# Cross-attention on one core: one ring of three PSUM banks for maxima products and turns, and maxima products spread singly over a pair of key tiles

### Which function is being tuned?

```python
q = rope((ln(x) @ ca_wq + ca_bq).reshape(B, 256, 16, 8) * 8 ** -0.5)
k = rope((y @ ca_wk + ca_bk).reshape(B, 1601, 16, 8))
v = (y @ ca_wv + ca_bv).reshape(B, 1601, 16, 8)
p = softmax(einsum('blhd,bmhd->bhlm', q, k), axis=-1)
x = x + einsum('bhlm,bmhd->blhd', p, v).reshape(B, 256, 128) @ ca_wo + ca_bo
```

### What does the change do?

`mb` (two banks) and `pX` (one bank) become `ring`, three banks that all their users take in turn, in the order of the list `RING`; a user waits until the one three places before it has been read. In a full pair, the five maxima products stood as two, two and one (before the first scores, before the second scores, behind the values); now one stands at each of five places. The values product is cut into its two key tiles, with one maxima product ahead of each and one behind the last. The turns move from the end of a pair to between the first and second scores. On ScalarE the copy of a turn moves from between the two exponentials of the next pair to behind both of its own pair, and the four copies of the turned queries move into pair 5. VectorE's normalization and output addition move to the ends of their pairs.

```diff
-    ITEMS_AT = [(2, 2, 1)] * 6 + [(2, 0, 0)]
+    MAXIMA_AT = [(1, 1, 1, 1, 1)] * 6 + [(1, 1, 0, 0, 0)]
...
-        mb = [ctx.enter_context(nc.psum_tensor(f"{name}_mb{i}", [P, 512], F32)) for i in range(2)]
+        ring = [ctx.enter_context(nc.psum_tensor(f"{name}_ring{i}", [P, 512], F32)) for i in range(NRING)]
         pO = ctx.enter_context(nc.psum_tensor(f"{name}_pO", [P, 512], F32))
-        pX = ctx.enter_context(nc.psum_tensor(f"{name}_pX", [P, 512], F32))
...
+            def take(use):
+                i = AT_RING[use]
+                if i >= NRING:
+                    before = RING[i - NRING]
+                    if before[0] in BY_DVE:
+                        pe.wait_ge(r_dve, DVE_DONE[before])
+                    else:
+                        pe.wait_ge(r_act, ACT_DONE[before])
+                return bank(use)
...
-                    if at >= 2:
-                        pe.wait_ge(m_red, at - 1)
-                    nc.tensor.matmul(mb[m % 2][:, 0:CH], QM[:, t % 2, j, qt * P:(qt + 1) * P],
+                    to = take(("M", t, m))
+                    nc.tensor.matmul(to[:, 0:CH], QM[:, t % 2, j, qt * P:(qt + 1) * P],
...
                 for kp in range(KP):
                     nt, nk = (s, kp + 1) if kp + 1 < KP else (s + 1, 0)
-                    max_items(s + 2, items_of(kp, 0))
-                    if kp == 1 and closes:
-                        turn_output(s - 1)
-                    if kp == 2 and closes:
-                        project_output(s - 1)
-                    if live:
+                    maxima_products(s + 2, maxima_at(kp, 0))
+                    if s >= 0:
                         key_scores(nt, nk, 0)
-                    if kp == 0 and s >= 1:
-                        turn_values(s - 1)
-                    max_items(s + 2, items_of(kp, 1))
-                    if live:
-                        key_scores(nt, nk, 1)
-                        values(s, kp)
-                    max_items(s + 2, items_of(kp, 2))
+                    maxima_products(s + 2, maxima_at(kp, 1))
                     if kp == 0:
                         turn_queries(s + 1, "S")
                     if 1 <= kp <= 4:
                         turn_keys(s + 3, kp - 1)
                     if kp == 5:
                         turn_queries(s + 3, "Q")
+                    if kp == 2 and closes(s):
+                        turn_output(s - 1)
+                    if s >= 0:
+                        key_scores(nt, nk, 1)
+                    maxima_products(s + 2, maxima_at(kp, 2))
+                    values(s, kp, 0)
+                    maxima_products(s + 2, maxima_at(kp, 3))
+                    values(s, kp, 1)
+                    maxima_products(s + 2, maxima_at(kp, 4))
+                    if kp == 0 and s >= 1:
+                        turn_values(s - 1)
+                    if kp == 3 and closes(s):
+                        project_output(s - 1)
...
                     probabilities(s, kp, 0)
                     if kp == 0 and s >= 1:
                         values_copy(s - 1)
-                    if kp == 1:
+                    probabilities(s, kp, 1)
+                    if kp == 0:
                         shifted_copy(s + 1)
-                    if 2 <= kp <= 5:
-                        keys_copy(s + 3, kp - 2)
-                    probabilities(s, kp, 1)
-                    if kp == 1 and s >= 1 and (s - 1) % G1 == G1 - 1:
+                    if 1 <= kp <= 4:
+                        keys_copy(s + 3, kp - 1)
+                    if kp == 5:
+                        queries_copy(s + 3)
+                    if kp == 2 and closes(s):
                         output_copy(s - 1)
-                queries_copy(s + 3)
```

More of the change, by code:

```diff
@@ L1433, in kw @@
         return LAST if kt == KT - 1 else P
[L1437 to L1451, removed]
@@ L1452, in cross_attention, with maxima_at @@
-    PX_AT = {u: i for i, u in enumerate(PX_ORDER)}
-    BY_DVE = ("O", "P")
-    ITEMS_AT = [(2, 2, 1)] * 6 + [(2, 0, 0)]
-    def items_of(kp, place):
-        first = sum(sum(x) for x in ITEMS_AT[:kp]) + sum(ITEMS_AT[kp][:place])
-        return range(first, first + ITEMS_AT[kp][place])
+    MAXIMA_AT = [(1, 1, 1, 1, 1)] * 6 + [(1, 1, 0, 0, 0)]
+    def maxima_at(kp, place):
+        first = sum(sum(n) for n in MAXIMA_AT[:kp]) + sum(MAXIMA_AT[kp][:place])
+        return range(first, first + MAXIMA_AT[kp][place])
@@ new lines, in closes @@
+    def closes(s):
+        return s >= 1 and (s - 1) % G1 == G1 - 1
+    RING = []
+    for s in range(-3, TASKS):
+        for kp in range(KP):
+            for place in range(5):
+                if 0 <= s + 2 < TASKS:
+                    RING += [("M", s + 2, m) for m in maxima_at(kp, place)]
+                if place == 1 and kp == 0 and 0 <= s + 1:
+                    RING += [("S", s + 1)] * (s + 1 < TASKS)
+                if place == 1 and 1 <= kp <= 4 and s + 3 < TASKS:
+                    RING.append(("K", s + 3, kp - 1))
+                if place == 1 and kp == 5 and s + 3 < TASKS:
+                    RING.append(("Q", s + 3))
+                if place == 4 and kp == 0 and s >= 1:
+                    RING.append(("O", s - 1))
+                if place == 1 and kp == 2 and closes(s):
+                    RING.append(("A", s - 1))
+                if place == 4 and kp == 3 and closes(s):
+                    RING.append(("P", s - 1))
@@ L1460, in cross_attention @@
+    RING += [("O", TASKS - 1), ("A", TASKS - 1), ("P", TASKS - 1)]
+    AT_RING = {u: i for i, u in enumerate(RING)}
+    BY_DVE = ("M", "O", "P")
+    DVE_DONE = {u: sum(v[0] in BY_DVE for v in RING[:i + 1]) for i, u in enumerate(RING)}
+    ACT_DONE = {u: i + 1 - DVE_DONE[u] for i, u in enumerate(RING)}
+    NRING = 3
     with ExitStack() as ctx:
@@ L1488, in cross_attention @@
                 nc, ctx, name, xs, *norm, w, b, consts["rope"], identf, q_hi, q_lo, None,
-                [st[0][:, 0:512], st[0][:, 512:1024], st[1][:, 0:512], st[1][:, 512:1024]], [mb[0], mb[1], pO])
+                [st[0][:, 0:512], st[0][:, 512:1024], st[1][:, 0:512], st[1][:, 512:1024]], [ring[0], ring[1], pO])
         c_in, kv_free = sem("c_in"), sem("kv_free")
         kv_in = [sem(f"kv_in{i}") for i in range(2)]
-        blank, clear, k_hi, k_ready, q_split, v_ready = sem("blank"), sem("clear"), sem("k_hi"), sem("keys_ready"), sem("q_split"), sem("v_ready")
-        x_mm, x_act, x_dve = sem("x_mm"), sem("x_act"), sem("x_dve")
-        m_mm, m_red, m_neg = sem("m_mm"), sem("m_red"), sem("m_neg")
+        blank, clear, k_hi, keys_ready, q_split, v_ready = sem("blank"), sem("clear"), sem("k_hi"), sem("keys_ready"), sem("q_split"), sem("v_ready")
+        r_mm, r_act, r_dve, m_neg = sem("r_mm"), sem("r_act"), sem("r_dve"), sem("m_neg")
         st_mm, ex, pv, o_ev = sem("st_mm"), sem("ex"), sem("pv"), sem("o_ev")
@@ L1500, in half, with bank, filled @@
             return (t * KP + kp) * 2 + hp
+        def bank(use):
+            return ring[AT_RING[use] % NRING]
+        def filled(use):
+            return AT_RING[use] + 1
         @block.sync
@@ L1523, in keys @@
                 if hb >= 2:
-                    pool.wait_ge(x_mm, PX_AT["K3", 2 * (hb - 2) + 1] + 1)
+                    pool.wait_ge(r_mm, filled(("K", 2 * (hb - 2) + 1, 3)))
                 for lo in (1, 1 + HD1):
@@ L1529, in keys @@
                 nc.gpsimd.tensor_tensor(ksrc[:, slot, :, :, 1 + 2 * HD1:1 + 3 * HD1], k,
-                                        ksrc[:, slot, :, :, 1:1 + HD1], ALU.subtract).then_inc(k_ready, 1)
+                                        ksrc[:, slot, :, :, 1:1 + HD1], ALU.subtract).then_inc(keys_ready, 1)
             def queries(bb):
@@ L1534, in queries @@
                 if bb >= 2:
-                    pool.wait_ge(x_mm, PX_AT["S", 4 * (bb - 2) + 3] + 1)
+                    pool.wait_ge(r_mm, filled(("S", 4 * (bb - 2) + 3)))
                 for lo, part in ((1, q_hi), (1 + HD1, q_lo), (1 + 2 * HD1, q_hi)):
@@ L1587, in turn_keys @@
                     return
-                fill((f"K{i}", t))
-                pe.wait_ge(k_ready, t // 2 + 1)
+                pe.wait_ge(keys_ready, t // 2 + 1)
+                to = take(("K", t, i))
                 for n, kt in enumerate(range(TG * i, min(TG * i + TG, KT))):
                     wd = kw(kt)
-                    last = nc.tensor.transpose(pX[:, n * P:n * P + wd],
+                    last = nc.tensor.transpose(to[:, n * P:n * P + wd],
                                                ksrc[0:wd, t // 2 % 2, kt, t % 2 * HG:t % 2 * HG + HG, :].rearrange("p j r -> p (j r)"),
                                                identf[0:wd, 0:wd])
-                last.then_inc(x_mm, 1)
+                last.then_inc(r_mm, 1)
             def turn_queries(t, what):
@@ L1599, in turn_queries @@
                     return
-                fill((what, t))
                 if what == "Q":
@@ L1604, in turn_queries, with maxima_products @@
                     pe.wait_ge(m_neg, t + 1)
```

(109 more changed lines are left out.)

### What did one profiled run look like?

How to read it: one execution, slowest core, us unless ns; L and a number is a source line. 1 busy time by engine, 2 the same in 40 slices (tenths; PEclk the granted TensorE clock), 3 DMA queues, 4 the chain that set the end, 5 groups by cost and what they waited for, 6 DMA issues and landing times. The chain is left out here.

```text
span 2987.4 us, 58598 instructions
## 1 busy us (share of the span) xinstructions
PE 2819.5 (94%) x21160; PEld 2101.7 (70%) x21160; DVE 1943.8 (65%) x4052; ACT 1718.7 (58%) x4055; POOL 322.2 (11%) x392
## 2 busy tenths in 40 slices
PE   7999999999999999999999985996999999999997
PEld 6888888888888888888888873663555555555554
DVE  5665666666666666666666667777666666666662
ACT  4555565555555555555556652662466666666665
POOL 1101002002002002002002004224010100101000
PEclk9999999999999999999999997997799999999998
DMA  2000100100100100100100000002000000000000
GB/s 73 20 23 6 38 5 5 39 4 5 39 4 7 37 4 7 37 4 7 37 5 7 26 5 10 0 0 80 1 24 1 24 24 1 24 24 1 1 1 23
DMA packets 34631, 51.05 MB, mean 17 GB/s; under 512 B 4056, under 2 KB 31072, under 8 KB 32480
## 3 DMA queue, kind: packets, MB, share of 16 engines
q1 hardware_dynamic: 34528, 49.61, 5.1%
HBM read 26.53 MB, written 14.68 MB: 14 GB/s over the span
## 5 line engine op out<-in xcount | busy, mean ns | idle before, releaser
L636 DVE TENSOR_REDUCE mx<-S 128x1 f32<-128x402 f32 x1024 | 572.9, 573 | 406.9 <-PE S L348 404.6
L532 ACT ACTIVATE prob<-S,negm 128x402 f32<-128x402 f32 (+1 forms) x1024 | 605.6, 595 | 249.6 <-DVE negm L639 248.2
L1796 DVE TENSOR_REDUCE ca_mxc<-ca_mb 128x1 f32<-128x402 f32 x1024 | 553.4, 573 | 249.6 <-PE ca_mb L1621 238.2
L439 PE MATMUL tb<-identf,prob 128*128 128x128 f32 (+1 forms) x3328 | 503.4, 274 | 4.8 <-ACT prob L532 4.8
L1621 PE MATMUL ca_mb<-ca_KX,ca_QM 128*128 128x402 f32 x1024 | 423.3, 450 | 48.7 <-DVE ca_mxc L1796 41.2
L439 PEld LDWEIGHTS tb<-identf,prob 128*128 128x128 f32 (+1 forms) x3328 | 407.6, 140 | 83.4 <-issue 24.2
L1732 ACT ACTIVATE ca_pT<-ca_st 128x1024 f32<-128x1024 f32 (+1 forms) x448 | 419.2, 969 | 38.4 <-PE ca_st L1639 36.4
L346 PE MATMUL S<-cTh,qh 128*128 128x402 f32 x1024 | 428.0, 418 | 8.7 <-ACT prob L532 6.6
L540 ACT COPY pT<-tb 128x512 f32<-128x512 f32 (+1 forms) x512 | 215.9, 422 | 378.9 <-PE tb L439 378.9
L645 DVE COPY pT<-tb 128x512 f32<-128x512 f32 x512 | 349.6, 683 | 111.9 <-PE tb L439 111.9
L372 PE MATMUL pO<-pT,V 128*64 128x256 f32 (+1 forms) x3328 | 399.7, 385 | 0.0
(11 more groups left out here) (221 smaller groups left out, 3074.9 us busy)
## 6 DMA issues: line engine op xcount, KB each, us to landing
kv_scratch<-kv SPq DMA_DIRECT2D x8, 1664.0 KB, 6.6
ca_kvb<-kv_scratch SPq DMA_DIRECT2D x8, 1664.0 KB, 7.1
Mr<-M SPq DMA_DIRECT2D x64, 128.0 KB, 2.0
ctx_tok<-in_ctx SPq DMA_DIRECT2D x8, 768.0 KB
out<-xs SPq DMA_DIRECT2D x4, 256.0 KB, 2.3
wq_sb<-in_L_xattn_wq SPq DMA_DIRECT2D x1, 512.0 KB, 3.9
wk_sb<-in_L_xattn_wk SPq DMA_DIRECT2D x1, 512.0 KB, 4.8
wv_sb<-in_L_xattn_wv SPq DMA_DIRECT2D x1, 512.0 KB, 5.1
```

Of the source, the lines that this page charges most:

```text
L439: last = nc.tensor.transpose(tb[g % 2][0:w, i * P:(i + 1) * P], prob[:, k % 2, kt * P:kt * P + w], identf[:])
L532: nc.scalar.activation(prob[:, k % 2, c * CH:c * CH + CH - lo], S[:, c, lo:CH], ACT.Exp, bias=negm[:, k % 2:k % 2 + 1], accum_out=dens[:, ...
L636: nc.vector.reduce_max(mx4[:, k % 2, c:c + 1], S[:, c, 0:CH], AX.X).then_inc(mx_c, 1)
L1796: nc.vector.reduce_max(mxc[:, t % 2, qt, j, c:c + 1], mb[m % 2][:, 0:CH], AX.X).then_inc(m_red, 1)
```

### What were the times without the change?

| | before |
|---|---|
| time, median of 3 runs | 2997.02 us (2990.71 to 2997.74) |
| profiled execution: own time, span | 2989.19 us, 2987.4 us |
| granted TensorE clock over the span | 0.978 |
| TensorE busy (matmuls) | 2819.5 us, 94% |
| VectorE busy | 1943.8 us, 65% |
| ScalarE busy | 1718.7 us, 58% |
| maxima products: first and last start | 2069.2 us, 2906.8 us |

### Faster or slower?

The kernel now needs 2.0% more time.

The changed kernel takes 3063.9 us (median of four runs, 3035.62 to 3096.64) against 2994.34 us before (four runs, 2990.71 to 2997.74), 70 us more. The slowest of the four runs lies apart from the others, and without it the ratio is 1.020, with an interval of 1.013 to 1.027. That slowest run is the profiled one, 3096.64 us with a span of 3094.8 us; it shows the cause at its largest. The four runs differ by their mean granted TensorE clock: 0.962 in the one of 3036 us, 0.953 and 0.952 in those of 3060 and 3068 us, 0.939 in that of 3097 us. In the profile before it was 0.978, and in the 19 runs of the kernel before that stand beside the first experiments 0.972 to 0.978.

A forecast was written before the change was run, and what follows sets the result against it. The prediction took in-order TensorE, with its bank waits and shape-change gaps, to bound the kernel. Removing 85 us of waits against adding 77 to 106 us in full pairs and some 6 us in half pairs gave 3005 us, range 2960 to 3045.

The forecast's parts named there:

- What sets the pair: Steady cross-attention: TensorE's in-order work, bank waits and shape-change gaps set a full pair's 4.05 us; VectorE and ScalarE not full.
- What is removed: Steady cross-attention: maxima products' load waits for VectorE and the copy of the queries nearly vanish, 85 us of at most 130.
- What is added: Full pairs: eight shape changes instead of five, isolated products and cut values, 0.4 to 0.55 us each, 77 to 106 us.
- The net of 0 to 25 us slower: Whole kernel: waits removed against shape changes added leave it 0 to 25 us slower, about 8.
- The other side: Full pairs: a product followed by values costs only its columns, about 0.2 us added, ending near 2955 us; faster, chance 0.33.

The follow-up runs named there:

- the first experiments: Three variants of the changed kernel: half pair's two products together, 2998.72 us; four products per task issued twice, 3021.28 us; full pairs' products in twos, 3001.47 us.

### Why was the prediction wrong: the work was priced right, the clock was not?

The forecast was 3005 us, in a range of 2960 to 3045; measured were 3063.9 us, 70 us more than before. The main cause of the 70 us is the granted clock of TensorE. About 14 us are work (26.5 us per task instead of 26.0 at full clock, 30 tasks); the other 56 us are stretches at 1.2 GHz that the kernel before did not have in its steady part, in which all tasks overlap. With one line put back, the two products of the half pair standing together again, the kernel took 2999 us instead of 3064, and only 9 of those 65 us are work saved at full clock. With four products of each task issued twice round the half pair, it took 3021 us: more work and less time.

The four runs of the changed kernel bear the split out, by an estimate from their granted clocks. The missing share of the clock, twice, times the span is the time at half clock: 231, 287, 294 and 378 us, against some 155 us in the runs of the kernel before (0.974 in the median). A microsecond at half clock loses 0.41 us, since a task took 44.1 us wholly at half clock and 26.15 us at full clock in the run with the half pair put back. That gives 31, 54, 57 and 90 us for the clock; with 14 us for work taken off, the four runs were 27, 52, 60 and 88 us slower than the kernel before.

- **What sets the pair: right.** TensorE's own order, its gaps and its waits for a bank set the pair, with VectorE and ScalarE not full. Two rewritings that change only where products stand moved a task by 0.3 and 2.2 us.
- **What is removed: right.** The forecast let nearly all waits for VectorE and for the copy of the queries go, 85 us of a bound of 130. In a stretch of 130 us at full clock none is left. Its size was not measured by itself; once the values were put back in one run and the half pair mended, the rest of the change was 60 us faster than the kernel before (2933 against 2993 us), which is in keeping with it.
- **What is added: right, within its range.** Single products were priced at 0.38 us until the next shape can start and the cut of the values at 0.1 us more, 0.4 to 0.55 us per pair. The trace shows 0.38 us ahead of scores and of values alike, and 1.14 us for two halves of the values with their gaps against 1.00 us for the whole. The cut, with the product between the halves, costs 0.3 us per pair, some 55 us over the kernel (24.3 instead of 26.15 us per task with the values whole). The Trainium skill, in "TensorEngine Tiling (Array Packing)", Key Properties, says that a change of tiling mode drains TensorE; the 0.13 to 0.41 us that stand between loads at such changes at full clock in these traces agree.
- **The net of 0 to 25 us slower: right for the work alone**, about 14 us. The direction came out as the likeliest one forecast, but four fifths of the distance have a cause that the forecast did not have.
- **The step that failed** is one that the sum never spelled out: that every row, read at full clock, holds after the change. All prices came from a stretch whose granted clock is 1.00, and the steady part was taken to stay there. It did not: in the profiled execution it spent 253 us at half clock, where a task but for its first 1.9 us takes 43.4 us.
- **The other side**, 2955 us if a product ahead of values cost only its columns, did not come: that product holds TensorE 0.38 us, the same as one ahead of scores.

What brought the clock down is shown only in part. Every fall in the steady part, in each of the four kernels with the ring that had any, began 1.1 to 2.2 us behind the end of a task's last maximum, just behind the half pair. The changed kernel had six, 253 us together; with the half pair's two products together (2999 us) there was one of 3.4 us, with the values whole as well (2933 us) two of 3.4 us, and with the values whole and the maxima products in twos (3001 us) four of 10.2 us. So in the changed kernel the split half pair is what makes the time at half clock long, but a fall needs neither that split nor cut values. More TensorE work put there stopped the falls in the profiled execution, while TensorE had no idle time either with the falls or without them. The rival, that a TensorE without pauses is slowed for being too busy, is refuted by that run.

That the work there is too thin is argued, not shown. The split of the half pair put into the kernel before brought no fall (2993 us, 1.00 throughout), and the kernel before, whose TensorE is busy for 95% of its steady part, waits at the same place (a task's last maximum stands at 2410.60 us) and has no fall:

```profile
2410.89 0.30 PEld L1621 LDWEIGHTS ca_mb<-ca_KX,ca_QM 128*128 128x128 f32 x2 [0.41 <-ACT ca_QM L1747]
2411.68 0.30 PEld L1639 LDWEIGHTS ca_st<-ca_QS,ca_KX 32*128 32x128 f32 x4 [0.49 <-ACT ca_pT L1732]
```

What the kernels with the ring share there, the new order of turns, copies and products, was not varied by itself. The Trainium skill, in "TensorE: Matmul & The Clock Gate", Part 1, holds that the half rate is the default and activity releases it; the run with four products doubled, whose clock stayed at 1.00 through the steady part, agrees. Why one low stretch lasts 10 us and another 72 us, and so why the runs of the changed kernel spread over 61 us, stays open too.

### What carries over to other kernels?

Price every change of tile shape on TensorE as an instruction, and cut a run of small tiles only if the wait it removes costs more than the gaps it adds: here the ring with spread products was worth 60 us only once the values were left whole and the half pair's two products together. And when a rearrangement changes the order of TensorE's work, look at the granted clock before at anything else: an engine with no idle time in the profile can still fall to half speed, and moving one product of a short stage gave back 65 us here, 56 of them by the clock.

### What did the runs show of the hardware?

The clock fell without any idle time of TensorE over half a microsecond ahead of it: in the 4 us before the first fall of the changed kernel's steady part the longest gap between loads was 0.41 us and the busy share full. Once low, it could stay low for 72 us under unbroken work, and for 140 us from the start of cross-attention on in the run with the half pair's two products together, where a task at half clock took 44.1 us. In the kernels with the ring every such fall began at the same place of a task, 1.1 to 2.2 us behind the end of its last maximum. A product ahead of the values (32 columns a head) holds TensorE as long as one ahead of the scores (32 rows a head): 0.38 us from its load to the next.
